# Graph network on one core: the last layer as one program, and one evacuation of the matrix build moved to VectorE

**Profile.** One profiled execution on the slowest core, in us unless ns is written; L12 is line 12 of the kernel. 1 busy time (PEld: TensorE's weight loads), 2 busy tenths in 40 slices (PEclk: granted clock), 3 DMA queues, 4 the chain that ended last, 5 costly groups with the idle time before them and its releaser, 6 DMA issues. The chain is left out here.

```text
span 3079.8 us, 85192 instructions
## 1 busy us (share of the span) xinstructions
PE 2456.7 (80%) x31941; PEld 2216.6 (72%) x31942; DVE 2053.9 (67%) x5155; ACT 865.7 (28%) x2453; POOL 608.1 (20%) x1022
## 2 busy tenths in 40 slices
PE   2011478888799999967799999899998999948996
PEld 2011477877799999952699998899998999923445
DVE  6899888888644444331688888788887898830002
ACT  0000378888300000000333333343333333300001
POOL 0077777771000000000011112111111000000000
PEclk7555688898899999988799999999998999969996
DMA  1255366665200000058233332333332333248871
GB/s 49 80 162 159 114 203 206 205 217 209 94 2 2 2 2 2 2 198 371 77 127 126 126 126 101 114 116 125 124 126 103 126 130 139 108 170 363 341 318 36
DMA packets 119318, 415.61 MB, mean 135 GB/s; under 512 B 32508, under 2 KB 57912, under 8 KB 96312
## 3 DMA queue, kind: packets, MB, share of 16 engines
q1 hardware_dynamic: 49954, 319.48, 27.6%
q10 hardware_dynamic: 55846, 91.91, 8.3%
q0 software_dynamic: 13312, 1.30, 0.5%
HBM read 318.82 MB, written 93.79 MB: 134 GB/s over the span
## 5 line engine op out<-in xcount | busy, mean ns | idle before, releaser
L2903 PE MATMUL e_z_ps<-e_weighted_hot,e_edge 128*128 128x128 f32 x3900 | 555.0, 284 | 29.5 <-PE e_edge_ps L2889 15.1
L3106 DVE TENSOR_SCALAR e_weighted_hot<-iota_free,att_dst_loc,e_attention 128x128 f32<-128x128 f32 x1950 | 563.9, 351 | 1.8 <-ACT e_attention L2981 0.9
L2883 PE MATMUL e_edge_ps<-e_node_parts,e_hot_in 128*128 128x128 bf16 (+1 forms) x5850 | 540.6, 220 | 11.4 <-POOLq L3072 10.3
L2903 PEld LDWEIGHTS e_z_ps<-e_weighted_hot,e_edge 128*128 128x128 f32 x3900 | 480.5, 193 | 41.0 <-issue 23.9
L2886 PE MATMUL e_edge_ps<-e_node_parts,e_hot_in 128*128 (+1 forms) x5850 | 490.7, 193 | 0.0
L2055 POOL DMA_INDIRECT bucket_slots<-sent_rec,sent_index x416 | 426.6, 1025 | 272.6 <-DVE sent_index L2108 146.2
L2883 PEld LDWEIGHTS e_edge_ps<-e_node_parts,e_hot_in 128*128 128x128 bf16 x5850 | 395.2, 99 | 21.7 <-POOLq L3072 11.7
L2978 ACT COPY e_edge<-e_edge_ps 128x256 f32<-128x256 f32 (+1 forms) x525 | 187.3, 357 | 719.2 <-DVE e_scored L3093 667.3
L2886 PEld LDWEIGHTS e_edge_ps<-e_node_parts,e_hot_in 128*128 128x128 bf16 x5850 | 357.7, 98 | 0.1
L2354 PE MATMUL chip_hop_ps<-fast_parts_even,counts_on_chip 128*128 128x192 bf16 x3125 | 263.8, 248 | 23.6 <-DVE fast_parts_even L2372 12.3
L2354 PEld LDWEIGHTS chip_hop_ps<-fast_parts_even,counts_on_chip 128*128 128x128 bf16 x3125 | 261.4, 99 | 25.9 <-issue 23.7
(11 more groups left out here) (300 smaller groups left out, 3297.0 us busy)
## 6 DMA issues: line engine op xcount, KB each, us to landing
e_hot_in<-hot_rows SPq DMA_DIRECT2D x75, 1664.0 KB, 6.6
by_norm_rows<-weight_rows SPq DMA_DIRECT2D x57, 1600.0 KB, 21.4
by_weight_rows<-weight_rows SPq DMA_DIRECT2D x25, 1600.0 KB, 23.2
hot_rows<-build_hot_out ACTq DMA_DIRECT2D x150, 256.0 KB
weight_rows<-build_w_out ACTq DMA_DIRECT2D x150, 256.0 KB
send_keys<-key_rows SPq DMA_DIRECT2D x16, 1664.0 KB
e_attr_in<-attr_cols SPq DMA_DIRECT2D x75, 224.0 KB, 7.0
bucket_slots<-sent_rec,sent_index POOLq DMA_INDIRECT x416
```

What stands on the lines that cost most here:

```text
L2883: nc.tensor.matmul(place[:, D:3 * D], hot_at(r, 0, j), of(j if j < B else b, k, slice(D, 3 * D)), start=(t % 2 == 0 and k == 0), stop=Fals ...
L2903: mm = nc.tensor.matmul(z_ps[:, r, 0:P], edge[:, q, t, :], weighted[:, q, t, :], start=(q == 0 and t == 0), stop=(4 * q + t == J - 1))
L3106: ins = nc.vector.tensor_scalar(weighted[:, q, t, :], g.iota_free[:, :], w.dst_loc[:, bass.ds(tile, 1)], att[:, q, t:t + 1], ALU.is_equal, ...
```

**Timings so far.**

- median of 3 executions: 3083.32 us (3081.52 to 3083.56)
- the profiled execution: 3084.98 us, span 3079.8 us
- last op of the attention: ends at 2722.5 us of the span
- norm and scaling ahead of the sweeps: 2723.1 to 2739.4 us
- row loads begin, first matmul of the sweeps: 2739.7 us, 2750.5 us
- last ScalarE copy begins in sweeps 1, 2, 3: 2846.6, 2931.6, 3016.5 us
- theta program, last norm, store: 3023 to 3058.8, 3058.8 to 3069.1, to 3079.8 us
- busy share of the span: PE 80%, DVE 67%, ACT 28%, POOL 20%

**Task.**

```python
def _propagate(x, row, col, edge_weight, n_nodes):
    deg = segment_sum(edge_weight, row, num_segments=n_nodes)
    deg_inv = where(deg > 0, rsqrt(where(deg > 0, deg, 1.0)), 0.0)
    norm = deg_inv[row] * edge_weight * deg_inv[col]
    return segment_sum(norm[:, None] * x[col], row, num_segments=n_nodes)

def _L3_gnn_ref(x, edge_index, edge_weight, theta_forward, theta_backward):   # K = 3
    Tx_0 = x
    Tx_1 = _propagate(x, ...)
    out = Tx_0 @ theta_forward[0] + Tx_1 @ theta_backward[0]
    for i in range(1, 3):
        Tx_2 = _propagate(Tx_1, ...)
        out = out + Tx_2 @ theta_forward[i] + Tx_1 @ theta_backward[i]
        Tx_1 = Tx_2
    return out

x = _layernorm(x + _L0_gnn_ref(x, src, dst))              # ten hops over the counts
x = _layernorm(x + _L1_gnn_ref(...))                      # one weighted sum
x = _layernorm(x + _L2_gnn_ref(...))                      # three attention layers
x = _layernorm(x + _L3_gnn_ref(x, ...))                   # three weighted hops and the thetas
```

**Change tried.** The program behind the attention becomes one block. Three of the matrix rows are loaded during the attention (behind the loads of its first layer) into slots of their own; the ring has 11 slots in all, so that there are 53 loads, 50 of them in the block. The input's norm and scaling go by five groups of five blocks. The products with the thetas stand in TensorE's queue between the pairs of rows: the features are turned and multiplied in sweep 1, the sums of a sweep in the next, and those of the last sweep by the matmul that adds the halves. The last norm, whose mean is taken ahead from the sum and from a centred theta, and the store go by the seven chunks. In the build, the last unit of each block of seven is evacuated by VectorE (L2155) and no longer by ScalarE (L2187).

```diff
-    by_act = lambda u: u % Q % 2 == 1 or u % Q == Q - 1
+    by_act = lambda u: u % Q % 2 == 1
...
             for l in range(L):
                 layer(sp, l, load)
+                if l == 0:
+                    for s in range(LastRows.EARLY):
+                        sp.dma_start(g.last.early[:, s, :], g.weight_rows[s]).then_inc(g.last.early_in[s], 16)
...
+class LastRows:
+
+    EARLY = 3
+
+    def __init__(self, nc, S, ctx, right):
+        self.early = right("last_early_rows", [P, self.EARLY, S.blocks * P])
+        self.early_in = [ctx.enter_context(semaphore(nc, f"last_early_landed_{s}")) for s in range(self.EARLY)]
 
 
 def last_layer_by_rows(nc, g, S):
 
+    B, G, K, RING, EARLY = S.blocks, S.ring, 3, 11, LastRows.EARLY
...
+        ring = sb("rows", [P, RING - EARLY, B * P])
+        both = sb("both", [P, B * P])
+        scaled = [sb("scaled_even", [P, B, D]), sb("scaled_odd", [P, B, D])]
+        z = sb("z", [P, B, D])
+        fold = sb("fold", [P, K + 1, D])
+        theta_pair = sb("theta_pair", [P, P])
+        raw = sb("theta", [P, 2 * K, D])
+        part = sb("part", [P, 2, 8, D])
...
+        back_at = lambda n: acc[:, 7 if n % 2 == 0 else chunk_orders[0][0], 0:4 * D]
...
+            for n, (b, s, after) in enumerate(loads):
+                if n >= EARLY:
+                    if after is not None:
+                        sp.wait_ge(used, after + 1)
+                    sp.dma_start(row(s), g.weight_rows[b]).then_inc(landed[s], 16)
+            for n, c in enumerate(chunk_orders[K - 1]):
+                sp.wait_ge(normed, n + 1)
+                rows = slice(c * CW, c * CW + width(c))
+                if c < NC - 1:
+                    sp.dma_start(g.out[rows, :].rearrange("(b p) d -> p b d", p=P), z[:, blocks_of(c), :]).then_inc(stored, 16)
+                else:
+                    sp.dma_start(g.out[c * CW:S.n, :], z[0:S.last_rows, B - 1, :]).then_inc(stored, 16)
+            sp.wait_ge(stored, NC * 16)
...
+            def turn(r):
+                since(pe, turned_sb, r)
+                for k in range(4 * r, min(4 * r + 4, PAIRS)):
+                    n = min(2, B - 2 * k)
+                    mm = nc.tensor.transpose(acc[0:n * D, 7, k % 4 * P:k % 4 * P + P],
+                                             g.x[:, 2 * k:2 * k + n, :].rearrange("p b d -> p (b d)"), g.ident[:, :])
                 mm.then_inc(turned, 1)
 
+            def multiply_features(r):
+                if r == 0:
+                    pe.wait_ge(turned_sb, TURNS)
+                    pe.wait_ge(thetas_ready, 1)
+                since(pe, theta_read, r)
+                ks = range(PAIRS)[4 * r:4 * r + 4]
+                for k in ks:
+                    n = min(2, B - 2 * k) * D
+                    mm = nc.tensor.matmul(acc[:, 7, k % 4 * P:k % 4 * P + n], both[0:n, k * P:(k + 1) * P], theta_pair[0:n, 0:n],
+                                          start=(k == ks[0]), stop=(k == ks[-1]), skip_group_check=True)
+                mm.then_inc(theta_done, 1)
+
+            def multiply_sums(p, r):
+                pe.wait_ge(theta_read, p * THETAS + r)
+                ms = range(B)[octet(r)]
+                for m in ms:
+                    mm = nc.tensor.matmul(acc[:, 7, m % 8 * D:m % 8 * D + D], both[:, m * P:(m + 1) * P], fold[:, p, :],
+                                          start=(m == ms[0]), stop=(m == ms[-1]), skip_group_check=True)
+                mm.then_inc(theta_done, 1)
+
+            pe.wait_ge(made, 1)
+            for p in range(K):
+                own_steps = steps[p * B:(p + 1) * B]
+                order = chunk_orders[p]
+                if p:
+                    pe.wait_ge(finished, p * NC)
+                for i in range(0, B, 2):
+                    if p == 0 and i in (8, 10, 12, 14):
+                        if i == 8:
+                            pe.wait_ge(scaled_ready, NG)
+                        turn((i - 8) // 2)
+                    if p == 0 and i in (16, 18, 20, 22):
+                        multiply_features((i - 16) // 2)
+                    if p and i in (6, 10, 14, 18):
+                        multiply_sums(p, (i - 6) // 4)
+                    pair = own_steps[i:i + 2]
+                    if p == 0 and i < 8:
+                        pe.wait_ge(scaled_ready, max(b for b, _, _ in pair) // G + 1)
+                    for b, s, load in pair:
+                        pe.wait_ge(landed[s], load * 16)
+                    for n, c in enumerate(order):
+                        for k, (b, s, _) in enumerate(pair):
+                            half = slice(k * D, (k + 1) * D)
+                            mm = nc.tensor.matmul(acc[half, c, 0:width(c)], scaled[p % 2][:, b, :], row(s)[:, c * CW:c * CW + width(c)],
+                                                  start=(i == 0), stop=(i + k >= B - 2), skip_group_check=True)
+                            if i + 2 >= B:
+                                mm.then_inc(summed, 1)
+                            elif n == NC - 1:
+                                mm.then_inc(used, 1)
+                    if i + 2 >= B:
+                        pe.wait_ge(summed, (p + 1) * NC)
+                        pe.sem_inc(used, 1)
+                pe.wait_ge(theta_read, (p + 1) * THETAS)
+                for n, c in enumerate(order):
+                    pe.wait_ge(taken, p * NC + n + 1)
+                    if n >= 2:
+                        pe.wait_ge(finished, p * NC + n - 1)
+                    for j in range(width(c) // P):
+                        m = c * 4 + j
+                        if n == 1 and j == 0:
+                            pe.wait_ge(taken, p * NC + order.index(chunk_orders[0][0]) + 1)
+                        mm = nc.tensor.matmul(back_at(n)[:, j * D:(j + 1) * D], both[:, m * P:(m + 1) * P],
+                                              fold[:, 0 if p < K - 1 else K, :],
+                                              start=(j == 0), stop=(j == width(c) // P - 1), skip_group_check=True)
+                    mm.then_inc(folded, 1)
...
+            for r in range(TURNS):
+                cols = min(4, PAIRS - 4 * r) * P
+                act.wait_ge(turned, r + 1)
+                rows = slice(0, P) if r < TURNS - 1 or B % 2 == 0 else slice(0, D)
+                nc.scalar.copy(both[rows, r * CW:r * CW + cols], acc[rows, 7, 0:cols]).then_inc(turned_sb, 1)
+            for p in range(K):
+                for n, c in enumerate(chunk_orders[p]):
+                    act.wait_ge(summed, p * NC + n + 1)
+                    nc.scalar.copy(both[:, c * CW:c * CW + width(c)], acc[:, c, 0:width(c)]).then_inc(taken, 1)
+            for n, c in enumerate(chunk_orders[K - 1]):
+                count = width(c) // P
+                act.wait_ge(z_ready, n + 1)
+                since(act, end_var_ready, n - 1)
+                nc.scalar.activation(squares[:, n % 2, 0:count, :], z[:, blocks_of(c), :], ACT.Square).then_inc(squared, 1)
+                if n:
+                    before = blocks_of(chunk_orders[K - 1][n - 1])
+                    act.wait_ge(end_var_ready, n)
+                    nc.scalar.activation(end_root[:, before], end_var[:, before], ACT.Sqrt).then_inc(end_root_ready, 1)
...
+            for q in range(NG + 1):
+                if q < NG:
+                    m = slice(q * G, (q + 1) * G)
+                    step(nc.vector.tensor_tensor(g.h[:, m, :], g.h[:, m, :], g.x[:, m, :], ALU.add))
+                    step(nc.vector.tensor_reduce(mean[:, m], g.h[:, m, :], AX.X, ALU.add))
+                    step(nc.vector.tensor_scalar(mean[:, m], mean[:, m], 1.0 / D, None, ALU.mult))
+                    step(nc.vector.tensor_tensor(g.x[:, m, :], g.h[:, m, :], spread(mean[:, m], D), ALU.subtract))
+                    step(nc.vector.tensor_tensor(z[:, m, :], g.x[:, m, :], g.x[:, m, :], ALU.mult))
+                    step(nc.vector.tensor_reduce(var[:, m], z[:, m, :], AX.X, ALU.add))
+                    nc.vector.tensor_scalar(var[:, m], var[:, m], 1.0 / D, S.eps, ALU.mult, ALU.add).then_inc(var_ready, 1)
+                if q:
+                    m = slice((q - 1) * G, q * G)
+                    dve.wait_ge(root_ready, q)
+                    step(nc.vector.reciprocal(inv[:, m], root[:, m]))
+                    step(nc.vector.tensor_tensor(g.x[:, m, :], g.x[:, m, :], spread(inv[:, m], D), ALU.mult))
+                    nc.vector.tensor_tensor(scaled[0][:, m, :], g.x[:, m, :], spread(g.w_inv[:, m], D), ALU.mult).then_inc(scaled_ready, 1)
+
+            step(nc.vector.tensor_tensor(w_inv2[:, :], g.w_inv[:, :], g.w_inv[:, :], ALU.mult))
+            dve.wait_ge(theta_in, 12 * 16)
+            step(nc.vector.tensor_reduce(theta_mean[:, :], raw[:, 5:6, :], AX.X, ALU.add))
+            step(nc.vector.tensor_scalar(theta_mean[:, :], theta_mean[:, :], 1.0 / D, None, ALU.mult))
+            step(nc.vector.memset(theta_pair[:, :], 0.0))
+            nc.vector.tensor_copy(theta_pair[0:D, 0:D], raw[0:D, 0, :])
```

(152 more changed lines are left out.)

**After the run.** New time over old: 0.967, so faster.

The changed kernel takes 2980.94 us (median of 4 executions, 2978.49 to 2981.99) against 3082.42 us before (median of 4, 3080.9 to 3083.56): ratio 0.967, 95% interval 0.9653 to 0.9687, so 101.5 us less. The forecast was 3006 us with a range of 2990 to 3023: the right way, but 25 us short of the gain and outside the range. The profiled execution took 2981.99 us, span 2978.7 us.

What follows compares the result with a forecast made beforehand. It took DMA to bound sweep 1, with sweeps 2 and 3 moving towards TensorE's own time. Gains of 27 + 5 + 39 + 7 = 78 us, less 1 us for the larger program, gave 3006 us, range 2990 to 3023.

Steps and rivals of the forecast that it cites:

- Norm beside the loads, three rows ahead: Sweep 1, bound by DMA: loads start 16 us earlier and three fewer are needed (11.5 us), 27 us gained.
- Sweeps 2 and 3: Two loads fewer each, theta products offsetting the folding matmuls: 1.5 us gained each, plus 1 us after the first two; together 5.
- The pace of TensorE: Sweep 1: 0.85 us a chunk (0.58 us ScalarE copy, 0.27 us its wait), 13 x 7 chunks plus products; can just follow.
- Tail by chunks: Behind sweep 3: seven chunks at about 2.9 us, 21 in all, and 3 for the last store replace 63 us; 39 gained.
- The feared table loads between Square and Sqrt: Last chunks: ScalarE table loads would cost up to 18 us, one of the terms that make the range.
- Early loads hidden in the attention: Attention: the three early row loads should hide in it.
- the opposite case: Early loads and the features' new place slow the attention's 1860 us by 5%, 93 us, to about 3099 us; slower 0.025.
- The copy moved in the build: Build: VectorE takes 0.7 us of work and loses a 1.1 us wait; about 0.3 us gained in 25 blocks, 7 us.

**Why the prediction missed: right in the last layer, wrong by five times in the build.**

The kernel went from 3082.4 to 2980.9 us, where 3006 us (2990 to 3023) were forecast. The main cause of the outcome is the last layer as one program, which alone took the kernel to 3012.2 us (70.3 us less); the cause of the miss is the one moved copy in the build, which alone took it to 3050.2 us, 32 us less, where 7 were forecast. The two gains add up to 102.5 us, and the whole change gave 101.5. How the last layer's gain falls to its parts, the first three points below, is read from the traces; no run took one of them alone.

- **Norm beside the loads, three rows ahead: 27 us forecast, 24.9 measured.** The step was right: sweep 1 is bound by the DMA engines (share 1.01), so that its end moves with the time of the first load and, less exactly, the number of loads. The first load moved from 17 us behind the attention's end to 0.5 us.
- **Sweeps 2 and 3, 5 us forecast, 3.3 measured.** Right in kind: with two loads fewer in each, TensorE runs at its own pace, and the inserted theta products (1.93 us for eight blocks of 128 nodes, 5.8 us a sweep) take most of that back. The pace of TensorE was put at 0.85 us a chunk for a pair of rows; in the sweeps 14 of them take 10.89 us, 0.78 each.
- **Tail by chunks, 39 us forecast, 39.5 measured.** The stretch behind the last sweep shrank from 63.3 to 23.8 us, and the forecast met it by luck in its sizes: the seven chunks take 17.9 us (2.53 from one to the next) where 21 were put (2.9 each), and from VectorE's last operation to the span's end it is 5.9 us where 3 were put for the last store. The feared table loads between Square and Sqrt didn't come: behind the first root of the layer, ScalarE loads no table in the trace.
- **Early loads hidden in the attention: right.** Kernels with and without them have the stretch of hops and attention within 1909.7 to 1915.8 us. The price that the forecast put on the opposite case was misread: 5% of 1860 us, where the attention runs from about 1490 to 2722.5 us, 1230 us.
- **The copy moved in the build: 0.3 us per block forecast, 1.34 measured (17.92 to 16.58 us from one block to the next).** This is the step that failed, and in two ways.
  - The direct part was sized too small. The forecast set 0.7 us of new work on VectorE against its wait of 1.1 us. Put into VectorE's queue the 0.68 us copy lengthens it by 0.48 us (from 1.05 to 1.53 us between the begins of the two one-hot operations around it), and behind them 1.2 us go (from 2.35 to 1.13 us from the begin of the second to that of the next copy). At full clock, with everything else as it was, a block takes 16.60 us with the late copy and 15.9 with the early one: 0.7 us, 17 us over the build.
  - The second part was not seen at all: TensorE's granted clock. The profile gives it as a share of the full 2.4 GHz, and it has two levels, 1.00 and 0.50. In the kernel before it fell to 0.50 in each of the 24 blocks behind the first, right behind the 2.27 us in which TensorE waited for the copy: for about 3 us in most, and for about twice as long in six of them (those took 18.3 to 19.2 us). With 34 matmuls of no use in that idle time from the second block on, and the copy as late as ever, the clock held in all 24 of these blocks, and the kernel took 3050.9 us, 31.5 us less. The changed kernel gets about half of that: in the 24 blocks behind the first the clock held in 8, which take 15.8 to 15.9 us, and fell in 16, which take 16.5 us and more, most of them 16.6 to 16.9. What decides between the two in blocks that look alike is not shown. The Trainium skill, page "TensorE: Matmul & The Clock Gate", section "Part 1: The HAM clock gate", has it that the throttled state is the default and activity lifts it; in the build the trace agrees, with 0.50 granted behind the idle time, and 1.00 again after about 3 us in which TensorE was busy throughout.
  - What gained was that the copy came early, and not the move to VectorE. With the same copy left on ScalarE but put at the head of its work for the next block, the kernel took 3032.4 us, 18 us better than with the copy on VectorE. In the kernel before, what is copied had been ready in PSUM since 494.6 us and was taken at 498.5, since in program order the copy stood behind two operations that wait for VectorE, one of them by way of TensorE.

The profile before held the second part: the granted clock of the build is 0.88 from 400 to 700 us, and VectorE's waits for the weight sums are 16 us in that stretch. The forecast took two rows of one turn of the block and stopped there.

**What to carry to other kernels.**

A wait that TensorE has once in every pass of a loop is priced twice: by the wait that it hands on, and by the matmuls behind it, if the granted clock falls. Look at the clock in stretches of 1 us behind the idle time, and at who waits for TensorE in the next microseconds. A result that sits ready in PSUM while its reader's queue stands on something else is first moved forward in that queue, before it is given to another engine. And a filler of matmuls in the idle time, written where no sums are under way in its PSUM bank, tells the price of the clock by itself, in one run.

**What the runs showed of the hardware.**

- An idle time of TensorE of 0.83 us, 0.56 us of matmuls and another 2.27 us idle were followed by about 3 us or more at a granted clock of 0.50, in each of the 24 passes behind the first (17.9 us in the mean). With the second idle time at 0.72 us and a third at 0.53 us, the clock fell in some passes and held in others that look alike (16.6 and 15.9 us).
- 34 matmuls of 128x128 bf16 took 2.07 us, and kept the clock at 1.00 in the 24 blocks that had them.
- The 0.68 us PSUM copy of VectorE, set between two of its other operations, cost 0.48 us.
- The mean granted clock of a whole execution does not tell the kernels apart: it is 0.954 with the new last layer alone, whose build has 0.88 from 400 to 700 us as before, and 0.908 with the filler, whose build has 1.00. The difference lies in the setup, where from 100 to 300 us the one trace gives 1.00 and the other 0.50, while the two groups of matmuls there take the same time in both (medians 177 and 165 ns). So there the value given says nothing of the pace.
